# Grouping a fused attention and MLP kernel's TensorE work: scores four heads at a time in four PSUM banks, row maxima in two

## The edit

Scores take four banks and row maxima two. `score_pair` waits for the exponentials of the pair four heads back instead of the banks of three heads back; `max_pair` waits, by its rule for two banks, until both maxima of the pair before have been read. The loop runs over four groups of four heads. A group is a pair of maxima, two score pairs, the values of the group before, a pair of maxima, and then MLP steps or the transpose of h2. h2's transpose uses the second of the two maxima banks, so the wait for its readers stands before the first pair of maxima. The banks of some MLP inputs, of the first transposes and of the last V projection move along, and so do the waits for them.

```diff
--- before.py
+++ after.py
@@ -29,6 +29,8 @@
 STACK_PARTS = ((0, 0, 1), (0, 1, 0))
 LAG = 4
 
+QUAD = 4
+
 FRONTS = 6
 
 
@@ -50,13 +52,13 @@
 M_G1, M_B1, M_G2, M_B2 = 0, 2, 4, 6
 
 
-B_Q, B_K, B_V, B_H1, B_DN, B_UP = 0, 1, 2, 5, 6, 7
-
-S_BANKS = (0, 1, 2)
-M_BANKS = (3, 4, 5)
+B_Q, B_K, B_V, B_H1, B_DN, B_UP = 0, 1, 2, 3, 6, 7
+
+S_BANKS = (0, 1, 2, 3)
+M_BANKS = (4, 5)
 VAL, ACC = 6, 7
 
-H2 = (VAL, M_BANKS[2])
+H2 = (VAL, M_BANKS[1])
 
 
 def build(nc, x_tok, x_feat, cols_in, hbd_in, ident_in, base_in, small_w, wc_in, wqkv_in, wf1_in, wdelta_in,
@@ -218,7 +220,7 @@
 
         def f1_bank(c, m):
 
-            return (S_BANKS[1] if c == B - 1 else ACC) if m == 0 else M_BANKS[m % 3]
+            return (S_BANKS[1] if c == B - 1 else ACC, S_BANKS[3], M_BANKS[1], M_BANKS[0])[m]
 
         def out_bank(c, t):
 
@@ -619,7 +621,7 @@
                         act.wait_ge(qk_saved[0], 16 * (FRONTS // 2))
                     if s >= 2 and j == 0:
                         act.wait_ge(pv_done, SET * i + s - 1)
-                    act.activation(probs[s % 2][:, j].rearrange("p t q -> p (t q)"), bank(S_BANKS[n % 3]), ACT.Exp,
+                    act.activation(probs[s % 2][:, j].rearrange("p t q -> p (t q)"), bank(S_BANKS[n % QUAD]), ACT.Exp,
                                    scale=DH ** -0.5).then_inc(exp_done, 1)
                     if n == 3 and i >= 1:
                         h2T_high(i - 1)
@@ -641,7 +643,7 @@
                     copy_negmax(1)
                     k_high(B - 1, M_BANKS[1])
                     oT_high(0)
-                    copy_v(B - 1, M_BANKS[2])
+                    copy_v(B - 1, S_BANKS[3])
                 else:
                     table(ACT.Gelu_apprx_tanh)
                     if i == 1:
@@ -1021,9 +1023,7 @@
                         pe.wait_ge(gelu_done, 4 * (b - 2))
                 if n >= len(banks) - 1:
                     pe.wait_ge(sm_read, NH * b + n + RT - len(banks))
-                if n == 2 and b == 1:
-                    pe.wait_ge(h1T_f_ready, B)
-                if n == 2 and b >= 2:
+                if n == 0 and b >= 2:
                     pe.wait_ge(h2T_hi, b - 1)
                     pe.wait_ge(h2T_f_ready, b - 1)
                 for t in range(TT):
@@ -1043,13 +1043,15 @@
                 m.then_inc(mtr_done, 1)
 
             def score_pair(i, n):
-                if n >= 2:
-                    pe.wait_ge(exp_done, NH * i + n - 1)
+                if n >= QUAD:
+                    pe.wait_ge(exp_done, NH * i + n - 2)
+                if n == 2 and i >= 2:
+                    pe.wait_ge(gelu_done, 4 * (i - 1) - 2)
                 for t in range(TT):
                     for r in range(RT):
                         g, e, _ = place(n + r)
                         row = r * ROWS
-                        m = pe.matmul(PS[:, S_BANKS[(n + r) % 3], t * P:(t + 1) * P],
+                        m = pe.matmul(PS[:, S_BANKS[(n + r) % QUAD], t * P:(t + 1) * P],
                                       k_stack[i % 2][row:row + MROW + 1, e, g, t * 128:(t + 1) * 128],
                                       q_stack[i % 2][row:row + MROW + 1, e, g, :], start=True, stop=True)
                 m.then_inc(st_done, 1)
@@ -1131,8 +1133,8 @@
                     pe.wait_ge(h2T_lo, c + 1)
                     if c == 0:
                         pe.wait_ge(w_lo, 3)
-                if half == 0 and m4 >= 1 and c + 2 < B:
-                    pe.wait_ge(sm_read, NH * (c + 2) + 13 + m4)
+                if half == 0 and m4 == 2 and c + 2 < B:
+                    pe.wait_ge(sm_read, NH * (c + 3))
                 col = slice(f * 128, (f + 1) * 128)
                 m = three(PS[:, f1_bank(c, m4), half * P:(half + 1) * P],
                           [(pair(wf1, full, k, col), pair(h2T, full, k, full)) for k in range(KT)])
@@ -1263,39 +1265,44 @@
             pe.wait_ge(relu_ready, B)
             pe.wait_ge(x1_ready, B)
             pe.wait_ge(negmaxT_ready, 1)
+            pe.wait_ge(h1T_f_ready, B)
             for i in range(B):
                 a, c = i - 1, i - 2
                 more = i + 1 < B
                 pe.wait_ge(m_stacked, 32 * (i + 1))
                 if i >= 1:
                     pe.wait_ge(a1o_ready, i)
-                for n in range(0, NH, RT):
+                for g in range(NH // QUAD):
+                    n = g * QUAD
+                    if g >= 1 and more:
+                        max_pair(i + 1, n - LAG)
                     score_pair(i, n)
-                    if n >= LAG and more:
-                        max_pair(i + 1, n - LAG)
-                    if n in (6, 10, 14):
-                        values(i, (n - 6) // 4, 0)
-                        values(i, (n - 6) // 4, 1)
-                    if c >= 0 and n in (0, 2, 4, 8):
-                        mlp_out(c, (4, 5, 6, 6, 7)[n // 2])
-                    if i == 0 and n == 0:
+                    score_pair(i, n + RT)
+                    if g >= 1:
+                        values(i, g - 1, 0)
+                        values(i, g - 1, 1)
+                        if more:
+                            max_pair(i + 1, n - LAG + RT)
+                    if c >= 0 and g <= 1:
+                        mlp_out(c, 4 + 2 * g)
+                        mlp_out(c, 5 + 2 * g)
+                    if a >= 0 and g == 0:
+                        h2_transpose(a)
+                    if a >= 0 and g >= 2:
+                        if c >= 0 and g == 2:
+                            pe.wait_ge(a2y_ready, c + 1)
+                        mlp_in(a, 0, g - 2)
+                    if i == 0 and g == 0:
                         project_q(B - 2, ACC)
-                    if i == 0 and n == 4:
+                    if i == 0 and g == 1:
                         pe.wait_ge(q_lo, B - 1)
                         project_k(B - 2, ACC)
-                    if i == 0 and n == 8:
+                    if i == 0 and g == 2:
                         pe.wait_ge(k_lo, B - 1)
                         project_v(B - 2, ACC)
-                    if i == 0 and n == 12:
+                    if i == 0 and g == 3:
                         pe.wait_ge(v_ready, B - 1)
                         project_q(B - 1, ACC)
-                    if a >= 0 and n == (4 if i == 1 else 2):
-                        h2_transpose(a)
-                    if a >= 0 and n == 12:
-                        if c >= 0:
-                            pe.wait_ge(a2y_ready, c + 1)
-                        mlp_in(a, 0, 0)
-                        mlp_in(a, 0, 1)
                 if more:
                     max_pair(i + 1, NH - LAG)
                 values(i, SET - 1, 0)
@@ -1309,7 +1316,7 @@
                     negmax_transpose(1)
                     project_k(B - 1, M_BANKS[1])
                     o_back(0)
-                    project_v(B - 1, M_BANKS[2])
+                    project_v(B - 1, S_BANKS[3])
                     project_o(0)
                     pe.wait_ge(q_lo, B)
                     pe.wait_ge(k_lo, B)
```

## What the kernel has to compute

```python
down = relu(einsum('bld,bnd->bln', x, Wd + dWd) + bd)        # dWd, dWu: from cond_256, one per sequence
x = x + einsum('bln,bdn->bld', down, Wu + dWu) + bu
g1, b1, g2, b2, a1, a2 = split(silu(t + c_embd) @ W_c.T + b_c)
h = layernorm(x) * g1 + b1
q, k, v = heads(h @ W_qkv.T + b_qkv)                         # 16 heads of 16
attn = softmax(q @ k.T / sqrt(16))
x = x + (attn @ v @ W_o.T + b_o) * a1
h = layernorm(x) * g2 + b2
x = x + (gelu_tanh(h @ W_f1.T + b_f1) @ W_f2.T + b_f2) * a2
```

## The kernel as it stood

| | |
|---|---|
| time, median of 3 | 354.77 us (354.13 to 354.81) |
| profiled execution, its own time | 355.27 us |
| its span | 353.5 us |
| PE (TensorE) matmuls busy | 313.0 us, 89% |
| PEld (weight loads) busy | 241.0 us, 68% |
| ScalarE (ACT) busy | 209.3 us, 59% |
| VectorE (DVE) busy | 206.6 us, 58% |
| GpSimd (POOL) busy | 105.1 us, 30% |
| chain that ended last | PE 74%, DMA 9%, ACT 7%, DVE 6% |

### Profiler output for the unedited kernel

One profiled execution on the slowest core, in us unless ns is written; L12 is line 12 of the kernel. 1 busy time (PEld: TensorE's weight loads), 2 busy tenths in 40 slices (PEclk: granted clock), 3 DMA queues, 4 the chain that ended last, 5 costly groups with the idle time before them and its releaser, 6 DMA issues.

```text
span 353.5 us, 6655 instructions
## 1 busy us (share of the span) xinstructions
PE 313.0 (89%) x2624; PEld 241.0 (68%) x2624; DVE 206.6 (58%) x414; ACT 209.3 (59%) x416; POOL 105.1 (30%) x92
## 2 busy tenths in 40 slices
PE   0698687999994898679999999999999999999996
PEld 0223136888883776446976976977977977966896
DVE  0023116766994267556778778778778778731743
ACT  0312014566657574454976976976976976976661
POOL 4000234555533605150044044044044044044130
PEclk9999999999999599958999999999999999999999
DMA  6999999499997005832724715615715711001000
GB/s 256 425 425 420 410 407 419 196 143 285 150 372 307 2 0 92 196 135 52 105 27 109 110 23 117 104 22 118 109 18 124 104 15 59 4 2 60 2 32 30
DMA packets 18079, 52.89 MB, mean 150 GB/s; under 512 B 2928, under 2 KB 5360, under 8 KB 14464
## 3 DMA queue, kind: packets, MB, share of 16 engines
q1 hardware_dynamic: 18048, 52.47, 52.4%
HBM read 41.82 MB, written 10.50 MB: 148 GB/s over the span
## 4 chain that ended last, share of the span: by engine, by line
PE 74%; DMA 9%; ACT 7%; DVE 6%; SPq 2%; issue 2%; POOL 0%; ACTq 0%; DVEq 0%
PE PS L917 35%; PE PS L1067 9%; PE PS L1052 7%; PE PS L1164 5%; PE PS L1033 5%; DMA ring<-wdelta_in 4%; ACT h2T_hi L475 2%; PE PS L941 2%; DMA base<-base_in 2%; PE PS L932 2%; PE PS L948 2%; PE PS L1077 2%; ACT probs L622 2%; DMA k_stack<-qk_scr 2%; PE PS L955 1%
## 5 line engine op out<-in xcount | busy, mean ns | idle before, releaser
L742 DVE TENSOR_REDUCE negmax<-PS 128x2 f32<-128x512 f32 x128 | 82.4, 686 | 18.5 <-PE PS L1033 15.9
L622 ACT ACTIVATE probs<-PS 128x512 f32<-128x512 f32 x128 | 69.4, 596 | 30.7 <-PE PS L1052 29.8
L1052 PE MATMUL PS<-q_stack,k_stack 49*128 49x256 f32 x256 | 34.4, 349 | 11.2 <-DMA q_stack<-negmaxT 5.1
L359 POOL TENSOR_TENSOR rs<-ve,neghalf 128x2 f32<-128x2 f32 x16 | 13.4, 840 | 94.1 <-DVE ve L686 93.4
L917 PE MATMUL PS<-wf_hi,g_hi 128*128 128x256 f32 x128 | 38.8, 303 | 0.0
L1052 PEld LDWEIGHTS PS<-q_stack,k_stack 49*128 49x128 f32 x256 | 20.6, 198 | 26.6 <-ACT probs L622 14.6
L1164 PE MATMUL PS<-ring,hbd 128*32 128x512 f32 x128 | 26.3, 762 | 13.7 <-DMA base<-base_in 10.7
L917 PE MATMUL PS<-h2T_hi,wf_hi 128*128 128x256 f32 x124 | 38.3, 309 | 0.0
L917 PE MATMUL PS<-wf_lo,g_hi 128*128 128x256 f32 x128 | 36.2, 283 | 0.0
L1067 PE MATMUL PS<-probs,v_all 128*32 128x256 f32 x512 | 36.0, 401 | 0.2 <-ACT probs L622 0.2
L917 PE MATMUL PS<-wf_hi,g_lo 128*128 128x256 f32 x128 | 36.1, 282 | 0.0
(11 more groups left out here) (125 smaller groups left out, 685.9 us busy)
## 6 DMA issues: line engine op xcount, KB each, us to landing
ring<-wdelta_in SPq DMA_DIRECT2D x16, 1024.0 KB, 16.3
qk_scr<-qk_parts SPq DMA_DIRECT2D x7, 1024.0 KB, 8.5
q_stack<-qk_scr SPq DMA_DIRECT2D x48, 128.0 KB, 4.7
k_stack<-qk_scr SPq DMA_DIRECT2D x48, 128.0 KB, 5.3
wf_f<-wf_in SPq DMA_DIRECT2D x2, 1024.0 KB, 12.9
a<-a_scr SPq DMA_DIRECT2D x8, 256.0 KB, 3.3
out<-X SPq DMA_DIRECT2D x7, 256.0 KB, 2.6
wc<-wc_in SPq DMA_DIRECT2D x1, 1024.0 KB
```

What stands on the lines that cost most here:

```text
L359: pool.tensor_tensor(rs[:, :], ve[:, :], neghalf[:, :], ALU.pow).then_inc(rs_ready, 1)
L622: act.activation(probs[s % 2][:, j].rearrange("p t q -> p (t q)"), bank(S_BANKS[n % 3]), ACT.Exp, scale=DH ** -0.5).then_inc(exp_done, 1)
L742: dve.tensor_reduce(negmax[:, :, r * NE * G + e * G + g], bank2(banks[n % len(banks)]), AX.X, ALU.max, negate=True).then_inc(sm_read, 1)
L1052: m = pe.matmul(PS[:, S_BANKS[(n + r) % 3], t * P:(t + 1) * P], k_stack[i % 2][row:row + MROW + 1, e, g, t * 128:(t + 1) * 128], q_stack[i ...
```

## Timing with the edit

Run time went up by 5.4%.

The changed kernel took 374.5 us (median of 4, 372.8 to 382.2) against 354.7 us before: 1.054 times as long, 95% interval 1.050 to 1.058. It is slower by about 20 us; 369 us was forecast, with a range of 360 to 375.

What follows compares the result with a forecast made beforehand. TensorE was taken to bound the kernel where the change acts; 1.2 + 1.5 - 0.6 = 2.1 us a step, about 11 us over steps 2 to 6, plus 3 and 0.5, gave 369 us from 354.7, range 360 to 375.

Steps and rivals of the forecast that it cites:

- Two banks for the row maxima: Maxima pairs in a full step: each needs both reductions before it, a 1.9 us cycle; TensorE stands 0.5 us, three times.
- h2's bank: First maxima pair behind h2's transpose, in a bank the transpose uses: TensorE stands 1.2 us a step, ScalarE's h2T_hi taking 1.15.
- The saving by regrouping: Full step: six excursions from mlp products become five, saving 0.4 us of switching, and a 0.2 us score-bank wait goes.
- Full steps together: Steps 2 to 6: waits added less savings make 2.1 us a step, about 11 us in all.
- Step 0: First step of the loop: adds 0.5 us.
- Step 1: No mlp products between its second and third pair, and h2 asked for earlier: an estimated 3 us added.
- Step 7 and the tail: Step 7, which has no maxima: adds nothing.

## Looking back

### Why the prediction was right in its direction and too low in its size

**Main cause.** The change made the kernel 20 us slower, 374.5 us against 354.7, by making TensorE, which had almost no idle time in a full step, wait for others. Eleven microseconds lie in the five full steps (28.50 us each instead of 26.30): there TensorE waits three times for VectorE's row maxima, which have two PSUM banks instead of three, and once for the readers of h2's transpose, which now shares a bank with the pair right behind it. Ten lie in step 0, where two VectorE instructions kept their old place while TensorE's order changed around them, so that TensorE waits twice for 3.04 us; with these two moved along, the time was 368.9 us. Step 1 and the end add little (+0.2 and -1.2 us).

The forecast was 369 us with a range of 360 to 375, and 374.5 lies within it by half a microsecond. That is in part luck: step 0 cost 9.5 us more than forecast, step 1 2.8 us less and the end 1.2 us less.

**Two banks for the row maxima: right.** The forecast was that a maxima pair must wait until both reductions of the pair before are done, in a cycle of 1.9 us, and that this costs 0.5 us three times a step. The trace has the pairs 1.88 to 1.90 us apart at those three places. With the maxima over half the keys these distances shrank by 1.52 us in sum and the step by 1.23 us, to 27.27, while the step of the kernel before stayed at 26.30; giving the kernel before two banks in its old order lengthened its step by 1.87 us, to 28.17. So this loss comes from the lack of the third bank and not from the new order. The Trainium skill, in "TensorEngine Tiling (Array Packing)", PSUM Bottleneck, says that tiling speeds up TensorE but not the reading of PSUM, which may become the limit. The trace agrees: four tiled maxima matmuls took TensorE 0.50 us by their record, and VectorE 1.29 us to reduce.

**h2's bank: right, and somewhat under-sized.** The forecast was that the first maxima pair, now behind h2's transpose and in one of its banks, makes TensorE stand 1.2 us. The pair starts 2.03 us behind the transpose's start; before, the next instruction (a score pair) started 0.53 us behind it, so 1.5 us are added. ScalarE and VectorE start to read 0.64 us behind the transpose's start, take 1.14 us, and the pair starts 0.25 us after they end: the forecast had the 1.15 us and almost nothing for the two handovers. With only this bank moved in the kernel before, one score pair inside the wait, its step grew by 1.06 us and its time to 360.5 us. The Trainium skill, in "PSUM — Partial Sum Buffer", PSUM bank collisions raise a hardware error, says that two engines may not use the same bank and quadrant at once, even in different columns. No run here tried that; every kernel waits.

**The saving by regrouping: right, as far as the traces tell.** Forecast were 0.4 us a step of switching between tiled and plain matmuls and 0.2 us for a score bank. The two kinds of wait cost 1.50 + 1.52 = 3.02 us a step and the step grew by 2.20, so 0.8 us came back. The wait for the score bank gave 0.22 of it. Another 0.26 us lie ahead of the transpose of o (0.93 us behind the negmax transpose instead of 1.19), and they do not belong to the regrouping: the kernel before with two maxima banks in its old order has them too (0.94 us), and the changed kernel with shorter maxima does not (1.21 us). The 0.34 us that remain are put down to switching. That part is argued from the sum and the trace, as no run varied the switching alone; with the waits relieved the step came to an estimated 25.9 us, 0.4 under the kernel before. The Trainium skill, in "TensorEngine Tiling (Array Packing)", Key Properties, says that changing the tiling mode drains TensorE. The trace fits that: a score pair of four matmuls between mlp products takes 0.44 us to the next product, so that two such trips cost 0.88, and two pairs in one trip take 0.67.

**Full steps together: right.** 2.1 us a step and 11 us for five were forecast; 2.20 and 10.95 were measured.

**Step 0: the step that failed.** The forecast gave it 0.5 us, and it lost 10.0. It looked at PSUM banks and at TensorE's order, and not at the order of VectorE's own program. In step 0 TensorE now issues maxima pairs 2 and 6 ahead of the projections of k of sequence 6 and q of sequence 7, while VectorE's program still has the low parts of these ahead of the pairs' reductions. VectorE stood until TensorE and ScalarE had delivered the projection, then reduced, and TensorE waited for the freed banks, 3.04 us twice. With the two low parts moved two maxima back the kernel took 368.9 us instead of 374.5. From its first scores to its negmax transpose step 0 took 23.44 us before, 33.69 with the change and 25.39 with VectorE's order mended, at granted TensorE clocks of 0.80, 0.71 and 0.91. Of the 8.3 us won back, 2.9 are waits (the two long ones went, shorter ones for exponentials came) and the rest goes with the clock; a part of that is chance between two traces, as the clock had come back to full at about 120 us in the one and at about 128 in the other, ahead of the first long wait. The times themselves say 5.6 us. The Trainium skill, in "PSUM — Partial Sum Buffer", Engine vs sequencer instructions, says that the queues of ScalarE and VectorE are strictly first in, first out; the trace agrees, with VectorE idle until 128.50 us although the matmuls of a maxima pair had ended at 124.73. The other 2.0 us of step 0 go with waits of 4.8 us for exponentials, against 0.7 before. At equal clock the rest is larger: with shorter maxima in both kernels and a clock of 0.92 in both, step 0 took 20.96 us in the old order and 25.05 in the new one with VectorE's order mended, 4.1 us more. No run varied ScalarE's extra copies in that step, so this part is argued from the trace.

**Step 1: 3 us forecast, 0.2 measured.** The waits did grow as forecast, from 5.5 to 8.4 us. They were given back by the clock: the granted clock was 0.78 over this step before and 0.89 after, and TensorE's busy time in it fell from 25.15 to 22.29 us. In the trace before, the whole stretch from 150.1 to 162.0 us was at 0.50, the lower level of 1.2 GHz, behind a stretch with waits; in the trace after, that low stretch runs only from about 159 to 165 us. The forecast had no term for the clock. The higher clock in step 1 cannot be put down to the waits in step 0: with VectorE's order mended, step 0 had none of the 3 us waits and a clock of 0.91, and step 1 still had 0.89 and took 30.66 us. The traces of the old order with shorter maxima, with two maxima banks and with h2's bank moved have 0.78 to 0.79 in step 1, those of the new order 0.89, 0.89 and, with VectorE's order mended, shorter maxima and other work inside the wait for h2T, 0.88 (only with the shorter maxima alone it was 0.73, in an execution at a low clock, 370.6 us). What in the new order shortens the stretch at the low clock was not isolated. The two windows of each trace show it (us; busy time and instructions of PE, PEld, DVE, ACT, POOL; granted clock; DMA share; GB/s), step 0 without its first 4 us, and step 1, before, then after:

```profile
119.61:139.09 19.48, 17.46 (x168) 12.59 (x166) 12.77 (x22) 12.99 (x28) 4.82 (x2) 0.86 0.16 32
139.09:169.62 30.53, 25.15 (x206) 18.24 (x207) 17.86 (x36) 15.59 (x31) 7.14 (x7) 0.78 0.56 126
```

```profile
119.76:149.06 29.30, 21.34 (x164) 14.44 (x163) 12.68 (x22) 12.98 (x28) 5.61 (x2) 0.74 0.17 27
149.06:179.76 30.70, 22.29 (x208) 16.61 (x207) 17.95 (x36) 15.51 (x32) 5.87 (x6) 0.89 0.54 121
```

**Step 7 and the tail: nothing forecast, -1.2 us.** Without maxima pairs the saving is what is left there. TensorE's waits are 1.8 us in both traces (a new one for h2T_hi of 0.6 us takes the place of two for exponentials), and its busy time falls from 47.1 to 46.0 us. No run tested this part.

**The sum.** 11 + 3 + 0.5 = 14.5 us was forecast; 10.95 + 0.17 + 9.97 - 1.19 = 19.9 us was measured between the profiles. With VectorE's order mended, the maxima taken over half the keys and one mlp step put inside the wait for h2T, the changed kernel came back to 356.3 us, 1.004 times the kernel before.

### What to carry to other kernels

When TensorE's order is changed, read the program of every engine that consumes its results in the new order too: an instruction left where it was, ahead of one that now comes first, costs a round trip through three engines, here a wait of 3 us each time. A bank taken from a producer and its consumer turns an overlap into a cycle; write down the cycle (0.43 + 1.29 us and handovers) and compare it with the work that lies between two turns, place by place. When two stages share a buffer, choose the one whose next writer comes latest, or put other work between: here the number of the bank alone was worth 1.06 us a step.

### What the runs showed of the hardware that was not expected

The granted clock hid a cost in one step. Step 1 took 30.70 us with 2.9 us more of waiting, where it had taken 30.53, at a clock of 0.89 instead of 0.78. It looks as if the stretch at the low clock had moved into step 0 with the waits there (0.74 instead of 0.86 from 119.6 us on), but with these waits gone, and 0.91 over the whole of step 0, step 1 still had 0.89; and in the old order with shorter maxima step 0 had 0.92 and step 1 0.78. The means over the whole profile, 0.966 before and 0.963 after, show nothing of this.

With all three causes relieved the profiled execution took 353.6 us, at a clock of 0.979, while the median of ten executions was 356.3 us: one profile can't rank two kernels that are half a per cent apart.
